# Copies, splitting, the exponential and the counting rearranged under the up projections of a routed expert layer

### What does this kernel compute?

```python
def gate(xf, wg):                                  # 2048 tokens, 32 experts
    scores = softmax(xf @ wg.T)
    sg = scores.reshape(-1, 8, 4)
    _, gtop = top_k(sg.max(-1), 4)                 # four of eight groups
    masked = where(group kept, sg, -inf)
    _, idx = top_k(masked, 4)                      # four experts of a token
    w = scores[idx]; return w / (w.sum() + 1e-9), idx

pos = (cumsum(one_hot(idx)) * one_hot(idx)).sum(-1) - 1
keep = pos < cap                                   # the counting of places
h = silu(xe @ w1[e]) * (xe @ w3[e])                # "up": 33 units, the last one shared
out = (h @ w2[e]) * w                              # "down"
x = x + sum over experts(out) + shared

# second attention, on the same context for all tokens of a batch
kh = ctx @ Wk.T + bk
vh = ctx @ Wv.T + bv
```

### What does the change do?

Keys and values of the second attention are projected behind unit 11 and no longer behind unit 12, and VectorE copies them out of PSUM between its subtraction and its wait for the exponential. ScalarE computes the exponential ahead of unit 12 instead of ahead of unit 13. GpSimd makes all three parts of the keys behind its gate of unit 11, where it made one each behind the gates of units 16, 20 and 24. TensorE counts the places behind the last up projection; it did so ahead of unit 31. The kernel is otherwise as it was.

```diff
-        if self.biased:
-            act.activation(self.k[:, :], c.psum[k_bank][:, 0:S], ACT.Identity, bias=self.bk[:, :]).then_inc(self.k_taken, 1)
-        else:
-            act.activation(self.k[:, :], c.psum[k_bank][:, 0:S], ACT.Copy).then_inc(self.k_taken, 1)
+        act.activation(self.k[:, :], c.psum[k_bank][:, 0:S], ACT.Copy).then_inc(self.k_taken, 1)
...
+    def vector_keys(self, dve):
+        c, k_bank = self.c, self.banks[0]
+        dve.wait_ge(self.k_ready, 1)
+        dve.tensor_scalar(self.k[:, :], c.psum[k_bank][:, 0:S], self.bk[:, :], None, ALU.add).then_inc(self.k_taken, 1)
+
+    def vector_values(self, dve):
+        c, v_bank = self.c, self.banks[1]
+        dve.wait_ge(self.v_ready, 1)
+        dve.tensor_copy(self.values[:, :, :], c.psum[v_bank][:, 0:OWN * D].rearrange("p (t d) -> p t d", t=OWN))\
+           .then_inc(self.v_copied, 1)
...
-    UNITS_BEFORE_COUNTS, UNITS_BEFORE_EXP = 31, 13
-
-    KEYS_AT, PARTS_AT = 12, (16, 20, 24)
+    UNITS_BEFORE_EXP, KEYS_AT, PARTS_AT = 12, 11, 11
...
     def tensor_ups(self, pe):
...
-            if n == self.UNITS_BEFORE_COUNTS:
-                self.count_places(pe)
             self.up(pe, n)
             if n == self.KEYS_AT:
                 self.host.tensor_keys(pe)
                 self.host.tensor_values(pe)
+        self.count_places(pe)
         pe.wait_ge(self.host.v_copied, 1)
...
     def scalar_ups(self, act):
...
-            if n == self.KEYS_AT:
-                self.host.scalar_keys(act)
-                self.host.scalar_values(act)
...
     def vector_route(self, chain, dve):
...
         dve.tensor_tensor(work, lg, all_of(flag[:, :]), ALU.subtract).then_inc(self.shifted, 1)
+        self.host.vector_keys(dve)
+        self.host.vector_values(dve)
         dve.wait_ge(self.exped, 1)
...
     def gpsimd_ups(self, chain, pool, first_sem):
...
-            if n in self.PARTS_AT:
-                self.host.gpsimd_part(chain, pool, self.PARTS_AT.index(n))
+            if n == self.PARTS_AT:
+                for part in range(PARTS):
+                    self.host.gpsimd_part(chain, pool, part)
```

### Where does the old version spend its time?

How to read it: one execution, slowest core, us unless ns; L and a number is a source line. 1 busy time by engine, 2 the same in 40 slices (tenths; PEclk the granted TensorE clock), 3 DMA queues, 4 the chain that set the end, 5 groups by cost and what they waited for, 6 DMA issues and landing times.

```text
span 383.4 us, 9120 instructions; the slowest of 8 cores (378.4 to 383.4 us)
## 1 busy us (share of the span) xinstructions
PE 354.4 (92%) x3243; PEld 264.7 (69%) x3243; DVE 252.6 (66%) x803; ACT 250.8 (65%) x588; POOL 156.1 (41%) x333
## 2 busy tenths in 40 slices
PE   5879999999999999998899899999987899999996
PEld 2545666666656554877698466998654468999995
DVE  6876688788698796439978845778777674422122
ACT  3585788888888885767665468324572488785461
POOL 7667567656361340648988741401122110000000
PEclk9998999999999999999999899999999899999999
DMA  4556456274574893050200994301400000000000
GB/s 125 128 148 187 126 168 209 56 215 106 170 207 117 255 269 127 8 123 10 83 3 1 297 327 121 83 2 42 179 2 2 0 3 3 3 2 0 9 2 8
DMA packets 39941, 37.60 MB, mean 98 GB/s; under 512 B 3749, under 2 KB 36952, under 8 KB 38872
## 3 DMA queue, kind: packets, MB, share of 16 engines
q1 hardware_dynamic: 39896, 37.01, 33.6%
HBM read 29.78 MB, written 7.21 MB: 96 GB/s over the span
## 4 chain that ended last, share of the span: by engine, by line
PE 64%; DVE 14%; ACT 10%; POOL 4%; issue 4%; DMA 2%; SPq 1%; POOLq 0%; DVEq 0%
PE bank L2305 12%; PE bank L2358 9%; PE bank L491 8%; PE bank L475 5%; PE bank L454 4%; PE bank L1350 3%; ACT qs L670 3%; ACT a_probs L702 3%; PE bank L1996 3%; DVE h_nmax L1899 3%; PE bank L1968 2%; PE bank L1885 2%; PE bank L1852 2%; DVE qs L1217 1%; PE bank L1538 1%
## 5 line engine op out<-in xcount | busy, mean ns | idle before, releaser
L769 DVE TENSOR_REDUCE a_nmax<-bank 128x2 f32<-128x512 f32 x128 | 82.2, 685 | 26.1 <-PE bank L454 25.6
L702 ACT ACTIVATE a_probs<-bank 128x512 f32<-128x512 f32 x128 | 70.9, 608 | 16.4 <-PE bank L475 15.6
L454 PE MATMUL bank<-ks,qs 96*128 96x256 bf16 x256 | 49.4, 275 | 2.5 <-DMA ks<-a_k_dram 1.9
L475 PE MATMUL bank<-qs,ks 128*128 128x256 bf16 x256 | 49.5, 275 | 1.5 <-ACT qs L670 1.5
L2305 PE MATMUL bank<-xnT,expert_weights 128*128 128x128 f32 x384 | 47.6, 277 | 0.0
L2305 PEld LDWEIGHTS bank<-xnT,expert_weights 128*128 128x128 f32 x384 | 44.9, 192 | 0.9 <-issue 0.5
L1899 DVE TENSOR_REDUCE h_nmax<-bank 128x2 f32<-128x512 f32 (+1 forms) x48 | 29.5, 640 | 13.1 <-PE bank L1885 10.4
L491 PE MATMUL bank<-a_probs,vaug 128*32 128x256 f32 x512 | 35.1, 393 | 1.8 <-ACT a_probs L702 1.7
L475 PEld LDWEIGHTS bank<-qs,ks 128*128 128x128 bf16 x256 | 21.1, 97 | 19.8 <-ACT a_probs L702 7.9
L1350 PE MATMUL bank<-xnT,expert_weights 128*128 128x256 f32 x132 | 31.2, 384 | 1.8 <-ACT ctxT L1382 1.8
L1979 ACT ACTIVATE own_probs<-bank 128x512 f32<-128x512 f32 (+1 forms) x48 | 25.4, 560 | 9.1 <-PE bank L1968 8.2
(11 more groups left out here) (348 smaller groups left out, 743.3 us busy)
## 6 DMA issues: line engine op xcount, KB each, us to landing
expert_weights<-in_f_weights SPq DMA_DIRECT2D x8, 1024.0 KB, 12.0
expert_weights<-in_f_weights SPq DMA_DIRECT2D x8, 792.0 KB, 6.6
ks<-a_k_dram SPq DMA_DIRECT2D x32, 96.0 KB, 3.5
expert_weights<-in_f_weights SPq DMA_DIRECT2D x4, 768.0 KB, 11.3
qs<-a_q_dram SPq DMA_DIRECT2D x14, 192.0 KB, 2.9
a_k_dram<-a_parts SPq DMA_DIRECT2D x8, 192.0 KB, 3.6
a_q_dram<-a_parts SPq DMA_DIRECT2D x7, 192.0 KB, 3.3
ks<-a_k_dram SPq DMA_DIRECT2D x6, 192.0 KB, 3.2
```

Source lines behind the costliest of these rows:

```text
L454: i = pe.matmul(bank[:, t * S:(t + 1) * S], q[:, t * P:(t + 1) * P], k, start=True, stop=True)
L475: i = pe.matmul(bank[:, t * S:(t + 1) * S], k[:, t * P:(t + 1) * P], q, start=True, stop=True)
L702: act.activation(probs[:, h % (2 * QUARTER), :], c.psum[SCB[(H * b + h) % len(SCB)]][:, :], ACT.Exp, scale=SCALE).then_inc(exp_done, 1)
L769: dve.tensor_reduce(nmax[:, h // 8, :, h % 8], c.psum[MAXB[h % 2]][:, :].rearrange("p (t k) -> p t k", t=2), AXX, ALU.max, negate=True).th ...
```

### How long did it take before?

| | |
|---|---|
| median of 3 runs | 381.98 us (381.67 to 385.29) |
| profiled execution, its own time | 385.15 us |
| span of the profiled (slowest) core | 383.4 us |
| spans of the 8 cores | 378.4 to 383.4 us |
| busy TensorE / VectorE / ScalarE / GpSimd | 354.4 / 252.6 / 250.8 / 156.1 us |
| chain that ended last, by engine | TensorE 64%, VectorE 14%, ScalarE 10%, GpSimd 4% |

### What did the forecast say?

The prediction took VectorE's routing chain, the later of two beside TensorE's ups, as the bound: 1.3 to 1.5 us sooner, less some 0.3 us to GpSimd, sums to minus 1.2 us, 380.8 us, 8 times in 10 between 379.6 and 382.2.

### Faster or slower?

New time over old: 0.9935, so faster.

| | before | after |
|---|---|---|
| median | 382.97 us | 380.0 us |
| ratio of the times | | 0.9935, 95% interval 0.992 to 0.995 |
| profiled execution, its own time | 385.15 us | 379.62 us |
| span of the slowest core | 383.4 us | 377.9 us |

The medians are of all 19 executions of each kernel; the ratio leaves out those in which the cores of one die ran at a lower clock, and it is not the quotient of the two medians. The ratio times 382.97 us is 2.5 us less (1.9 to 3.1). The spans of the slowest cores differ by 5.5 us, but most of the extra is not the change's: that core of the kernel before ran at a mean granted clock of 0.987. Cores at 1.000 are the ones to compare. These are from the views of the cores, the kernel before first, then the changed one.

What follows compares the result with a forecast made beforehand.

Steps and rivals of the forecast that it cites:

- The exponential sooner: Ahead of the exponential's table load: unit 12 and two copies leave, so VectorE's routing chain starts 1.31 us, up to 1.5, sooner.
- A loss of 0.3 us to GpSimd in the first steps of the chain: VectorE's routing chain: GpSimd's splitting and gates now run beside its first steps, taking some 0.3 us off the gain.
- The masks come as before: Behind VectorE's routing chain: the masks on VectorE and the downs, paced by TensorE, come as before; no gain counted.
- Splitting in GpSimd's idle time: GpSimd: three parts and two subtractions, some 3 us, move into its idle 3.83 us; later gates run at 0.7 to 0.8 us.
- TensorE's stalls, 2.4 us: TensorE's ups: waits of 0.85 and 0.92 us go, and about 0.6 of 0.97; the later VectorE chain sets the gain.
- The gain stays to the end: Behind the routing chain: the second attention starts as much sooner, so the sum stays minus 1.2 us.
- The way to end slower: GpSimd slows VectorE's chain until it gains nothing; the counting, now last, holds weights and downs by 1 us, giving 383.0 us.

### Why was the prediction right on the time and short on the gain?

The forecast was 380.8 us, 1.2 us less, within 379.6 to 382.2. Measured were 380.0 us and a ratio of 0.9935 (0.992 to 0.995), which is 2.5 us less. The direction was right and the time lay in the range; the sum was half of what came. That the time was in the range is in part luck. The forecast started from a median of 381.98 us for the kernel before, and the kernel before took 382.97 us when the two were compared. The measured ratio applied to 381.98 us gives 379.5, just outside.

The main cause of the outcome is that VectorE reached its first down sooner. Its chain runs from the exponential over the expert weights and two mask conversions to that down. Measured from ScalarE's first eviction of unit 11, the down starts 2.42 us sooner, and the x of the second half is finished 2.41 us sooner. 1.45 us of it come from the earlier exponential, 0.97 us from two mask conversions that no longer start while GpSimd's gates (its multiplications, one for each unit) are running. TensorE was only 0.6 us from setting the path in the kernel before, so its waits had to go too.

- **The exponential sooner: right.** The forecast took 1.3 to 1.5 us for it. It was done 1.50 us sooner relative to the eviction of unit 11. With only the exponential put back behind unit 12's eviction, the stretch from that eviction of unit 11 to the finished x grew from 41.35 to 42.73 us, by 1.38 us, and the weights came 1.38 us later. In the kernel before, the idle time ahead of unit 12's eviction took 0.21 us, the eviction 0.54 and the two copies 0.77. That run does not tell the two apart, since TensorE made unit 12 behind the projections there, and so later.
- **A loss of 0.3 us to GpSimd in the first steps of the chain: too much.** The way from the exponential to the weights took 19.13 us after and 19.08 before. The first multiplication of the chain did suffer, 0.93 us against 0.69, but a copy behind it took 0.41 us against 0.55 and the final product 0.22 against 0.39; the other steps lost 0.12. The term was 0.05 us over the whole chain, so the weights came 1.45 us sooner and not 1.2. The chain was not at its shortest: with the exponential put back, so that GpSimd was done before the last two products, it took 18.77 us.
- **"The masks come as before": this step failed.** They stand between the weights and VectorE's first down. The forecast had found that GpSimd's gates would end sooner and did not ask what ran beside them at their end. Before, the gates lasted to 24.66 us behind the eviction of unit 11 and lay over both masks, which took 0.85 and 0.94 us; after, they end at 21.14, ahead of the masks' start at 21.77, and the masks take 0.43 and 0.42. From start to end 1.73 us became 0.76. With GpSimd's splitting alone put back between its later gates, the masks took 0.85 and 0.94 us again and 1.17 us of the gain were lost, 0.91 of them up to VectorE's first down. With only GpSimd's splitting in one go and the counting behind the last up added to the kernel before, and the exponential left where it was, the masks took 0.43 and 0.42 us and 1.27 us were gained. No run changed the length of the masks and nothing else; these two are the nearest, one in each kernel.
- **Splitting in GpSimd's idle time: right.** The three parts and two subtractions ran from 168.43 to 171.64 us in the trace after, and the 21 gates behind them took 0.78 us each, with no idle time that the view shows.
- **TensorE's stalls, 2.4 us: right in size, and right that they do not set the gain.** Of 0.97, 0.85 and 0.92 us 0.33 were left. With GpSimd's splitting in one go and the counting last in the kernel before, the two later stalls of 0.85 and 0.92 us went, and only 1.27 us were gained, as TensorE then waited for VectorE, 0.45 us for the selection and 0.31 us for the weights. But they were needed: with the masks moved ahead of the exponential and nothing else changed, the kernel before gained 0.59 us and VectorE then waited 0.81 us for TensorE's down. With the counting put back ahead of unit 31 in the changed kernel the weights even came 0.53 us sooner, and 0.47 us were lost to TensorE's 1.31 us wait for the selection.
- **The gain stays to the end: right.** Behind the finished x both kernels took 169.0 us on a core with a granted clock of 1.000.
- **The way to end slower**, that GpSimd slows VectorE and the counting holds the weights, did not happen: the counting's matmuls ended at 186.85 us and VectorE read the counts at 188.06, behind its own part of the weights. GpSimd cost the chain 0.05 us, and 0.97 us were gained on the masks once it was done.

The 0.97 us are what the masks shortened on VectorE's path in this change, and not what masks alone are worth. With them moved ahead of the exponential the changed kernel needed only 0.15 us less in the stretch, and the kernel before 0.59, since TensorE's pace took over.

### What carries over to other kernels?

When an engine off the path gets done sooner, list what runs beside it at its end, and look for the same instruction with that neighbour idle: here VectorE instructions that "come as before" became half as long. Then ask which engine is next behind the one that sets the path; here TensorE was 0.6 us from setting it, so taking 1.7 us of masks off VectorE's path alone brought 0.59. A change of 0.6% is not read from the slowest core's span, which also holds the clock; a stretch between two events inside the same core gave it to a few hundredths of a microsecond.

### What did the runs show of the hardware?

- VectorE's conversion of 128x512 int32 to bf16, from SBUF to SBUF, took 0.41 to 0.43 us where it started with GpSimd idle. It took 0.85 to 0.94 us where it started while one of GpSimd's back-to-back multiplications of 128x256 was running, in the kernel before and in the changed one with the splitting put back. It took 0.59 and 0.62 us in the changed kernel with the masks moved ahead of the exponential, where a gate and then a step of the splitting were running. Running side by side is not enough: with the counting ahead of unit 31 a second conversion that directly followed such a first one took 0.42 us, although a multiplication of GpSimd had started 0.01 us ahead of it. The Trainium skill, page "SBUF — State Buffer", section "SBUF: two separate sides", has VectorE's instructions in a mode with two ports, and those with two SBUF inputs, share a pair of ports with GpSimd under an exclusive lock, which goes to the one that starts first. The masks have one SBUF input, so the rule bears on them only in such a mode, and no row names the mode. If they run in it, the masks should be longer where a gate started first, and the trace agrees on the times; the lock itself is in no row.
- The short product of two SBUF inputs, 128x64, took 0.59 us in the changed kernel, where it started at 187.44 us beside the last gate, and 0.23 us where GpSimd was idle, with the counting ahead of unit 31. The step that reads its 128x64 from PSUM took 0.22 to 0.23 us in both.
- GpSimd paid too, where VectorE had started first, and a mean over many gates hides it (0.79 us with masks beside the last of eight, 0.78 over the 21 of the changed kernel). One by one, a gate with no conversion beside it took 0.72 to 0.73 us. The gate that started in the middle of the first mask took 0.86 us in the kernel before, and 0.91 with the splitting put back. The gate that started beside the masks took 1.01 us with the counting ahead of unit 31.
